# Orders and engine shares in the attention and expert stages behind a slot-attention kernel

### Which function is being tuned?

```python
x = x + xattn(layernorm(x), ctx)     # 8192 context rows, 3 slot iterations with a GRU
x = x + attn(layernorm(x))
x = x + ffn(layernorm(x))

def attn(x):                         # 16 heads of 32, causal
    q, k, v = split(x @ w_qkv.T)
    q = rmsnorm(rope(q), q_norm_w); k = rmsnorm(rope(k), k_norm_w)
    p = softmax(where(causal, q @ k.T / sqrt(32), -inf))
    return (p @ v) @ w_out.T

def ffn(x):                          # 6 experts, 2 chosen by a router
    weights = router(x)              # tanh, anchors, top 2, softmax
    h = gelu(x @ w1)
    return sum_e(weights[e] * (h[e] @ w2[e]))
```

### Which lines change?

In the tail, orders on four engines move, and the low half of P is shared: VectorE subtracts the first block (512 columns), Pool the second (768), each with a semaphore of its own. Pool adds the rotated halves of tile n + 1 before it splits tile n; the turns of query and key tiles come one product later. ScalarE takes both blocks' exponentials before it rounds finished heads. The last head's product with V goes ahead of the second output product. In the expert stage the first hidden product goes ahead of the router's, the hidden products run five ahead rather than four, and ScalarE rounds a weighed tile before the next gelu. In the second slot iteration VectorE reads the weight sums after the second tile of the last group.

```diff
@@ gpsimd
             for n in range(2 * TT):
-                head_add(n)
+                if n == 0:
+                    head_add(0)
                 head_scale(n)
+                if n + 1 < 2 * TT:
+                    head_add(n + 1)
                 head_low(n)
-            def low_p(h, g):
-                a, b = P_SPAN[g]
-                pool.wait_ge(e_set, 2 * h + g + 1)
-                pool.wait_ge(p_high, 2 * h + g + 1)
+            def low_p(h):
+                a, b = P_SPAN[1]
+                pool.wait_ge(e_set, 2 * h + 2)
+                pool.wait_ge(p_high, 2 * h + 2)
...
             for h in range(H):
-                low_p(h, 0)
-                low_p(h, 1)
+                low_p(h)
@@ scalar
-                if n >= 2:
-                    keep_qk(n - 2)
+                if n >= 3:
+                    keep_qk(n - 3)
                 head_high(n)
...
                 if h >= 2:
-                    act.wait_ge(p_low, 2 * (h - 1))
+                    act.wait_ge((p_low_first, p_low_rest)[g], h - 1)
...
             for h in range(H):
                 exps(h, 0)
+                exps(h, 1)
                 if h >= 6 and h % 4 == 2:
                     att_halves((h - 6) // 4)
-                exps(h, 1)
...
-            for q in range(12):
+            def weighed_high(q):
                 act.wait_ge(hw_set, q + 1)
                 act.activation(hwh[:, 0, q], HW32[(q + 1) % 2], ACT.Copy).then_inc(hw_high, 1)
+
+            weighed_high(0)
+            for q in range(12):
+                if q + 1 < 12:
+                    weighed_high(q + 1)
                 if q + 4 < 12:
                     gelu(q + 4)
@@ vector
-                        dve.wait_ge(norm_sum, 3)
-                        dve.tensor_scalar(aw[:, 88:92], ps[6][:, 0:4], S_W ** -2, TINY, ALU.mult, ALU.add).then_inc(norm_in, 1)
-                        tiles(dve, plain, NG - 1)
+                        for j in range(RING):
+                            plain(NG - 1, j)
+                            if j == 1:
+                                dve.wait_ge(norm_sum, 3)
+                                dve.tensor_scalar(aw[:, 88:92], ps[6][:, 0:4], S_W ** -2, TINY, ALU.mult, ALU.add)\
+                                    .then_inc(norm_in, 1)
...
-                if n >= 2:
-                    keep_qk(n - 2)
+                if n >= 3:
+                    keep_qk(n - 3)
...
+            def low_p(h):
+                a, b = P_SPAN[0]
+                dve.wait_ge(e_set, 2 * h + 1)
+                dve.wait_ge(p_high, 2 * h + 1)
+                if h >= 2:
+                    dve.wait_ge(pv_mm, h - 1)
+                dve.tensor_tensor(p_lo[h % 2][:, a:b], e32[h % 2][:, a:b], p_hi[h % 2][:, a:b], ALU.subtract).then_inc(p_low_first, 1)
...
                     keep_m(h + 1)
+                low_p(h)
                 if h + 2 < H:
@@ tensor
-            for n in range(3 * TT):
-                if n + 1 < TT:
-                    turn_xn(0, n + 1)
+            turn_xn(0, 1)
+            qkv(0)
+            turn_xn(0, 2)
+            turn_xn(0, 3)
+            for n in range(1, 3 * TT):
                 qkv(n)
-                if n >= 2 and n - 2 < 2 * TT:
-                    turn_qk(n - 2)
+                if n >= 3 and n - 3 < 2 * TT:
+                    turn_qk(n - 3)
...
             def pv(h):
-                pe.wait_ge(p_low, 2 * h + 2)
+                pe.wait_ge(p_low_first, h + 1)
+                pe.wait_ge(p_low_rest, h + 1)
...
             attention_out(0)
-            attention_out(1)
             pv(H - 1)
-            attention_out(2)
-            attention_out(3)
+            for g in range(1, HG):
+                attention_out(g)
...
+            pe.wait_ge(xh_low, 2 * TT)
+            hidden(0)
             pe.wait_ge(x32_set, TT)
...
-            for q in range(3):
-                hidden(q)
+            hidden(1)
+            hidden(2)
...
             weight_rows(1)
+            hidden(4)
             for q in range(12):
...
-                if q + 4 < 12:
-                    hidden(q + 4)
+                if q + 5 < 12:
+                    hidden(q + 5)
```

More of the change, by code:

```diff
@@ L258, in slot_kernel @@
             sem(n) for n in ("s_mm", "s_max", "m_set", "m_turned", "m_kept"))
-        st_mm, e_set, p_high, p_low, pv_mm, att_set, att_high, att_low = (
-            sem(n) for n in ("st_mm", "e_set", "p_high", "p_low", "pv_mm", "att_set", "att_high", "att_low"))
+        st_mm, e_set, p_high, p_low_first, pv_mm, att_set, att_high, att_low = (
+            sem(n) for n in ("st_mm", "e_set", "p_high", "p_low_first", "pv_mm", "att_set", "att_high", "att_low"))
         att_in = [sem(f"att_in{g}") for g in range(HG)]
         qk_raw = sem("qk_raw_used")
+        p_low_rest = sem("p_low_rest")
         qk_kept_up = sem("qk_kept_up")
@@ L577, in _ @@
             for n in range(2 * TT):
-                head_add(n)
+                if n == 0:
+                    head_add(0)
                 head_scale(n)
+                if n + 1 < 2 * TT:
+                    head_add(n + 1)
                 head_low(n)
-            def low_p(h, g):
-                a, b = P_SPAN[g]
-                pool.wait_ge(e_set, 2 * h + g + 1)
-                pool.wait_ge(p_high, 2 * h + g + 1)
+            def low_p(h):
+                a, b = P_SPAN[1]
+                pool.wait_ge(e_set, 2 * h + 2)
+                pool.wait_ge(p_high, 2 * h + 2)
                 if h >= 2:
                     pool.wait_ge(pv_mm, h - 1)
-                pool.tensor_tensor(p_lo[h % 2][:, a:b], e32[h % 2][:, a:b], p_hi[h % 2][:, a:b], ALU.subtract).then_inc(p_low, 1)
+                pool.tensor_tensor(p_lo[h % 2][:, a:b], e32[h % 2][:, a:b], p_hi[h % 2][:, a:b], ALU.subtract).then_inc(p_low_rest, 1)
             for h in range(H):
-                low_p(h, 0)
-                low_p(h, 1)
+                low_p(h)
             row_powers(1 + TT)
@@ L803, in _ @@
                     head_squares(n + 1)
-                if n >= 2:
-                    keep_qk(n - 2)
+                if n >= 3:
+                    keep_qk(n - 3)
                 head_high(n)
-            for n in range(2 * TT - 2, 2 * TT):
+            for n in range(2 * TT - 3, 2 * TT):
                 keep_qk(n)
```

### What does the profiler show before the change?

How to read it: one execution, slowest core, us unless ns; L and a number is a source line. 1 busy time by engine, 2 the same in 40 slices (tenths; PEclk the granted TensorE clock), 3 DMA queues, 4 the chain that set the end, 5 groups by cost and what they waited for, 6 DMA issues and landing times.

```text
span 1598.8 us, 23716 instructions
## 1 busy us (share of the span) xinstructions
PE 1505.9 (94%) x7342; PEld 693.4 (43%) x7342; DVE 882.1 (55%) x1872; ACT 594.9 (37%) x1129; POOL 162.8 (10%) x258
## 2 busy tenths in 40 slices
PE   8999999999999999999989999999999896776877
PEld 4444444444444444444444444444444343453422
DVE  2477877777426545555533556666555626585312
ACT  2745444444213444433221234444323113584211
POOL 0111111111000000000000000000000203474000
PEclk9999999999999999999999999999999998998688
DMA  8366666655352333311123233333212120001000
GB/s 303 88 184 181 191 179 169 157 147 133 107 123 76 105 105 95 102 59 52 46 66 92 67 105 101 102 99 105 85 47 84 46 67 1 1 9 21 0 0 27
DMA packets 150319, 149.12 MB, mean 93 GB/s; under 512 B 87680, under 2 KB 87936, under 8 KB 150272
## 3 DMA queue, kind: packets, MB, share of 16 engines
q1 hardware_dynamic: 150000, 147.46, 31.8%
q0 software_dynamic: 272, 1.05, 0.2%
HBM read 105.48 MB, written 25.17 MB: 82 GB/s over the span
## 4 chain that ended last, share of the span: by engine, by line
PE 87%; DVE 8%; ACT 2%; issue 1%; DMA 0%; POOL 0%; DVEq 0%; SPq 0%; POOLq 0%; ACTq 0%
PE banks L1351 86%; DVE aw L1231 1%; DVE junk L1237 1%; PE banks L1575 1%; DVE diag L1009 1%; DVE pn L1342 0%; DVE ea L1039 0%; ACT h L825 0%; ACT qu L598 0%; ACT pn L862 0%; PE banks L1354 0%; DVE st L904 0%; DVE junk L1238 0%; DMA pn<-in_wk 0%; DVE hs L877 0%
## 5 line engine op out<-in xcount | busy, mean ns | idle before, releaser
L1351 PE MATMUL banks<-ah,pn 128*128 128x512 f16 x2304 | 530.3, 380 | 6.5 <-DVE ah L1059 6.4
L1351 PE MATMUL banks<-qu,pt 128*128 128x512 f16 x2304 | 529.7, 379 | 5.9 <-DVE qu L1030 3.4
L1351 PEld LDWEIGHTS banks<-ah,pn 128*128 (+1 forms) x2304 | 223.4, 98 | 285.0 <-issue 16.3
L1351 PEld LDWEIGHTS banks<-qu,pt 128*128 128x128 f16 x2304 | 224.8, 98 | 280.8 <-DVE ea L1039 5.4
L678 ACT ACTIVATE ea<-banks,st 128x512 f32<-128x512 f32 x192 | 149.2, 777 | 512.8 <-DVE st L1049 512.8
L1059 DVE SCALAR_TENSOR_TENSOR ah<-ea,st,ah 128x512 f16<-128x512 f32 x192 | 144.3, 752 | 151.8 <-ACT ah L683 151.8
L1351 PE MATMUL banks<-pn 128*128 128x512 f16 (+1 forms) x608 | 186.4, 468 | 26.1 <-DVE pn L1342 17.7
L1047 DVE TENSOR_REDUCE st<-banks 128x1 f32<-128x512 f32 x192 | 132.5, 690 | 109.3 <-PE banks L1351 109.3
L683 ACT ACTIVATE ah<-ea,st 128x512 f16<-128x512 f32 x192 | 138.6, 722 | 81.6 <-DVE st L1057 81.6
L1062 DVE SCALAR_TENSOR_TENSOR acc<-ea,st,acc 128x512 f32<-128x512 f32 x192 | 143.2, 746 | 0.0
L1351 PEld LDWEIGHTS banks<-pn 128*128 128x128 f16 (+1 forms) x608 | 75.5, 127 | 129.7 <-issue 61.5
(11 more groups left out here) (218 smaller groups left out, 1079.5 us busy)
## 6 DMA issues: line engine op xcount, KB each, us to landing
pt<-pt_scratch SPq DMA_DIRECT2D x128, 256.0 KB, 2.6
wr<-weight_units SPq DMA_DIRECT2D x84, 256.0 KB, 2.6
cx<-in_ctx SPq DMA_DIRECT2D x64, 256.0 KB, 2.9
pt_scratch<-pt SPq DMA_DIRECT2D x64, 256.0 KB, 2.9
weight_units<-wr SPq DMA_DIRECT2D x28, 256.0 KB, 3.0
cx<-in_wqkv_t SPq DMA_DIRECT2D x24, 256.0 KB, 2.7
cx<-in_w_t SPq DMA_DIRECT2D x24, 256.0 KB, 2.7
cx<-in_w SPq DMA_DIRECT2D x24, 256.0 KB, 2.7
```

The source lines that it names most:

```text
L1351: return pe.matmul(o, w, r, start=start, stop=stop, **kw)
```

### How long did it take before?

| | before |
| --- | --- |
| median time of three runs | 1598.27 us |
| time of the profiled execution | 1600.77 us |
| its span | 1598.8 us |
| PE busy | 1505.9 us, 94% |
| DVE busy | 882.1 us, 55% |
| ACT busy | 594.9 us, 37% |
| POOL busy | 162.8 us, 10% |

### What happened to the run time?

The kernel now needs 3.3% less time.

| | before | changed |
| --- | --- | --- |
| median | 1597.53 us (4 runs, 1596.26 to 1600.45) | 1546.68 us (4 runs, 1541.79 to 1547.38) |
| ratio | | 0.9673, 95% interval 0.9648 to 0.9697 |
| profiled execution, span | 1600.77 us, 1598.8 us | 1547.38 us, 1545.6 us |

The kernel became 51 us faster.

A forecast was written before the change was run, and what follows sets the result against it. In the last 280 us TensorE was taken as bound by chains on other engines; 17 + 9 + 5.5 + 2.6 + 2 - 6 = 30 us gave 1568 us, between 1556 and 1583, faster 0.95.

The forecast's parts named there:

- The expert waits: Expert network: TensorE's 17.7 us idle in nine waits for rounding behind the gelu should nearly go; 17 us counted.
- The clock: Expert network: TensorE runs at the lower clock behind each wait; without waits 9 us counted as gained.
- the ceiling of 15 us: Expert network: most the lower clock could give back over eight rounds, 7.05 us against about 5.2 a round.
- The query and key tiles: Query and key turns: Pool adds the next tile while waiting, cycle 4.7 to about 4 us; minus 5.5 us.
- The weight sums: Second slot iteration: VectorE's later norm read saves about 2 us.
- The attention: Attention: VectorE's loop sets the pace; plus 6 us for its added columns, minus 2.6 us for the earlier last pv.
- the share of P: Attention: VectorE takes 512 columns per head, part of its stall goes; net 0.4 us on sixteen heads, plus 6 us.
- the earlier last product with V: Attention's end: the earlier last pv hides the output transpose, minus 2.6 us.
- The feared case: Expert network: waits merely move to another buffer; with the extra VectorE cost, about 1606 us; slower given 0.03.
- Its other half: Attention: VectorE's extra work, taking turns with Pool, costs a full 0.9 us a head; same slower case, 0.03.

### Why was the prediction right in direction and too small?

**The main cause.** The kernel became 51 us faster mainly because the expert stage lost its waits on TensorE and with them most of its slow matmuls: 108.3 us became 76.0, 32 of the 53 us by which the traces differ. TensorE's idle time there fell from 18.4 to 0.1 us, and its busy time, for the same 328 matmuls, from 89.8 to 75.8 us. The orders of the expert stage alone made the kernel 29.9 us faster (ratio 0.9814). The rest is 11.4 us in the query and key stage, 4.9 us up to the end of the slot iterations and 4.6 us in the attention.

Stage by stage the traces gave 32.3 us where the forecast had 26 in the expert stage, 11.4 for 5.5 in the query and key stage, 4.9 for 2 at the weight sums, and in the attention a gain of 4.6 us for a loss of 3.4. These four make up the 23 us between the forecast and the traces; the attention, with a term left out, is the largest.

**The expert waits: right mechanism, right size.** The prediction said that rounding behind the gelu made TensorE wait 17.7 us, and that this would nearly go. No such wait is left; the last 255 matmuls run as one stretch of 59.1 us. What it did not see is that either order alone does it, but for the first wait: with only TensorE's order (the hidden products one further ahead, the first ahead of the router's) the kernel took 1569.3 us, with only the rounding moved 1574.6 us, with both 1568.9 us.

**The clock: mis-sized, and its rule too simple.** The prediction put the lower clock behind each wait at up to 15 us, from eight rounds at 7.05 us for 24 matmuls against about 5.2, and counted 9. Busy time fell by 14.0 us. But in the trace of before only six of the nine bursts behind a wait of 1.5 to 2.0 us were slow: three of 26 matmuls took 6.51 us at a granted clock of 1.00, while the bursts of 24 took 7.04 us at 0.76 or 8.13 us at 0.65 (another of 26 took 8.15 us, the last, of 40, 10.3 us). Against the shortest such bursts in any trace (5.35 us for 24, 6.51 us for 26, 8.63 us for the last 40) the six cost 11.2 us, 2 more than counted. The other 2.8 us lie ahead of the first wait, which the term did not cover: the router's 32 products took 7.00 us before, and 4.63 us with the first hidden product in front of them. So the ceiling of 15 us came near the measured 14.0 us by luck.

**The query and key tiles: only one of three terms.** The prediction priced the shorter Pool cycle, 5.5 us, from 4.7 to about 4 us a tile. (The idle 1.09 us of TensorE that it put ahead of each turn stood ahead of five of the eight.) The cycle gave 6.8 us, from the first turn to the last (33.5 us became 26.7; a tile went from 4.74 to 3.85 us). Two more terms lay in the same part of the diff: one product instead of two stands behind the last turn (5.57 us became 2.98 us up to the first maxima, 2.6 us), and the fourth tile's turn ahead of the second product let the first tile's turn come 1.9 us earlier, since VectorE splits the fourth tile before it starts on the first tile's norm. The three are lengths read from the trace; the orders together, alone in the kernel before, took 11.7 us off it.

**The weight sums: mis-sized.** The prediction put 2 us on the later read and gave no row for it. In the trace of before VectorE waits 6.0 us there, TensorE stood still for 4.05 us behind it, and the twelve matmuls after that took 4.19 us at a granted clock of 0.65, against 2.75 us at 1.00 with the later read. The later read alone took 6.4 us off the time and 5.1 us off the trace.

**The attention: a term left out.** The prediction said plus 6 us for the share of P and minus 2.6 us for the earlier last product with V. ScalarE's new order was not in the sum at all, and alone it shortens that stage by 5.9 us, from 85.1 us, and the time by 6.0 us: the rounding of finished heads no longer waits 2.15 us for a norm in front of the last exponentials; what else made up the 5.9 us stays open. The earlier product is worth 3.9 us there in its one trace, not 2.6, but its ten runs show no gain in time (ratio 0.9990, 0.9974 to 1.0006). Both are clear of the 84.2 to 87.5 us that this stage takes in traces with the code of before.

**The share: right sign, half the size.** With both blocks of P's low half put back on Pool and all else kept, the kernel took 1542.42 us against 1545.49 us beside it. So the share costs 3.1 us there, not 6. In the kernel before, the share alone showed no cost (1596.08 us against 1598.8). The prediction expected part of the stall of VectorE's small operations to go; in the changed kernel nearly all of it goes (0.675 us to 0.200 us for the first of the two, 0.346 us to 0.177 us for the second). That is 0.64 us a head against 0.69 us added, which leaves little cost in the round. But this account is not the whole cause: with the share moved behind the split of the maxima 0.44 us a head of the stall came back, and the time stayed the same (1545.11 us). Part of the cost shows at the end: behind the last maxima the stage took 19.8, 17.2 and 18.6 us in three traces of the changed kernel and 17.2 us in both without the share, while the heads took 60.5 to 62.9 us with it and 59.4 us without. How the cost divides between the two, and what causes it, is not settled, since they trade from run to run.

That the stall goes is a matter of phase: with the same share moved behind the split of the maxima, the first small operation took 0.643 us again, and the stage stayed at 79.2 us. "SBUF — State Buffer" of the Trainium skill (SBUF: two separate sides) says that VectorE and GpSimd share one pair of SBUF ports as an exclusive lock, held for a whole instruction, which VectorE needs in its two-port modes or, against a GpSimd operation that reads SBUF, with two SBUF inputs. The traces agree: a four-column VectorE operation ended with Pool's running subtraction, 0.97 us instead of 0.18, while four maxima read from PSUM under Pool's subtraction took 1.69 us, as they do without it.

**The rivals.** The feared case, that the expert waits only move to another buffer, did not happen in any of the runs with those orders: their expert stage is 75.7 to 79.7 us. Its other half, 0.9 us a head for VectorE's extra work, did not either: 3.1 us over sixteen heads is 0.2 us a head.

### What carries over to other kernels?

Where an in-order engine waits for a product that was only just issued, look for the order that puts the ready work in front, and price the wait together with the slower matmuls around it, each burst by its own length: here both came back once the stretch had no waits left. Go through every hunk of a diff and give each a term, the small reorderings too; here the three that were left out or priced low (ScalarE's order, the product behind the last turn, the read of the sums) came to 13 us (5.9 + 2.6 + 4.9). Judge a part of a few microseconds by the length of its own stage in the trace, against how much that length varies where the stage's code is unchanged (3.3 us here for the attention): a stage elsewhere that waits can change by more than the part is worth with no change of its code (the expert stage of before, by 8.1 us).

### What did the runs show of the hardware that was not expected?

- The lower clock does not follow every wait. Six kernels with the same expert code and the same waits of 1.5 to 2.0 us took 100.2 to 108.4 us for it; the burst of 24 matmuls behind the first wait took 5.35 us in one (granted clock 1.00) and 8.13 us in another (0.65). What decides it is not shown. Where the waits were gone, ten traces lay between 75.7 and 76.3 us.
- Cutting Pool's subtractions into pieces of 256 columns did not let VectorE through sooner overall: both of its small operations were then held up (0.441 and 0.488 us on average, 0.721 and 0.177 uncut).
- A subtraction of 512 columns on VectorE (0.69 us) ahead of four maxima shifted Pool's 1.64 us under them, which took a stall of 0.48 us a head off an operation that the share does not touch.
